# First expert stage: routing one step ahead, and the activation-table change moved to the fourth first-layer pair

### What is the reference?

```python
x = x + _L0_ffn_ref(_layernorm(x, axis=-1), Wm, bm, expert_emb, W1, b1, W2, b2, Wo, bo)

def _L0_ffn_ref(x, Wm, bm, expert_emb, W1, b1, W2, b2, Wo, bo):
    H, E, K = (8, 16, 2)                       # heads, experts, experts chosen
    h = x @ Wm + bm
    t = h.reshape(bs * L_ * H, HD)             # HD = 16
    logits = t @ expert_emb
    w = jax.nn.softmax(logits, axis=-1)
    topw, topi = jax.lax.top_k(w, K)
    hmid = jax.nn.gelu(jnp.einsum('td,edi->tei', t, W1) + b1, approximate=False)
    eo = jnp.einsum('tei,eio->teo', hmid, W2) + b2
    sel = jnp.take_along_axis(eo, topi[:, :, None], axis=1)
    comb = (sel * topw[:, :, None]).sum(axis=1)
    return comb.reshape(bs, L_, d) @ Wo + bo
```

### What does the change do?

In the order of a loop pass: the table change goes from n = 12 to n = 4. Both second-half combine groups of O and O's output projection are at n = 5 (they were at 0, 4 and 13). The layer norm of N is applied at 9, transposed at 10, copied at 12, projected at 13 and taken at 15 (they were at 24, 26, 27, 29 and 30), and N's routing logits and first top are at 27 and 28 of this pass (they were at 7 and 8 of the next). The rest of the top-2 chain of t is at 0, 7, 8, 12 and 16 (it was at 8, 12, 13, 16 and 19). `h_parts` has two buffers, and the first-layer weights are split in the memory of `prod`.

```diff
 scalar:
-                        if n == 12 and (live(t) or live(t.back(-1))):
+                        if n == 4 and (live(t) or live(t.back(-1))):
                             act.preload_act_table_set("natural_log_exp_and_others")
 vector:
+                choose_top(Step(0, 0))
...
+                        if n == 0 and live(N):
+                            stats_of(N)
+                        if n == 0 and live(t):
+                            key_first(t)
                         if n % 4 in (2, 3) and live(s):
                             weigh(s, u, n % 4 - 2)
-                        if n == 30 and live(t.back(-1)):
-                            take_h(t.back(-1))
                         if n == 5 and live(O):
...
                             dve.tensor_tensor(combT[:], misc[:], combA[:], ALU.add).then_inc(comb_ready, 1)
-                        if n == 5 and live(t.back(-1)):
-                            stats_of(t.back(-1))
+                        if n == 7 and live(t):
+                            mark_first(t)
+                        if n == 8 and live(O):
+                            add_y(O)
                         if n == 8 and live(t):
-                            choose_top(t)
-                            key_first(t)
-                        if n == 12 and live(t):
-                            mark_first(t)
-                        if n == 13 and live(t):
                             share_of(t)
                             top_second(t)
-                        if n == 15 and live(O):
-                            add_y(O)
+                        if n == 9 and live(N):
+                            normalise(N)
+                        if n == 12 and live(N):
+                            take_lnT(N)
+                        if n == 12 and live(t):
+                            key_second(t)
+                        if n == 15 and live(N):
+                            take_h(N)
                         if n == 16 and live(t):
-                            key_second(t)
-                        if n == 19 and live(t):
                             mark_chosen(t)
-                        if n == 24 and live(t.back(-1)):
-                            normalise(t.back(-1))
...
-                        if n == 27 and live(t.back(-1)):
-                            take_lnT(t.back(-1))
+                        if n == 28 and live(N):
+                            choose_top(N)
 tensor:
+                route_logits(Step(0, 0))
...
                             first_layer(M, n)
-                        if n % 4 in (1, 2):
-                            s, u = unit_before(M, n // 4)
-                            if live(s):
-                                second_layer(s, u, n % 4 - 1)
-                        if n == 0 and live(O):
+                        if n == 5 and live(O):
                             if live(t):
-                                pe.wait_ge(hT_ready, t.count(1, 1))
-                                pe.wait_ge(hhi_ready, t.count(1, 1))
+                                pe.wait_ge(shifted_ready, t.count(1, 1))
...
                             combine(O, 1, 0)
-                        if n == 4 and live(O):
                             combine(O, 1, 1)
-                        if n == 7 and live(t):
-                            route_logits(t, O)
-                        if n == 13 and live(O):
-                            project_out(O, t)
-                        if n == 17 and live(M):
+                        if n % 4 in (1, 2) and live(s):
+                            second_layer(s, u, n % 4 - 1)
+                        if n == 5 and live(O):
+                            project_out(O)
+                        if n == 10 and live(N):
                             if live(O):
                                 pe.wait_ge(y_added, O.count(1, 1))
                             if live(t):
                                 pe.wait_ge(shifted_ready, t.count(1, 1))
+                            transpose_input(N)
+                        if n == 13 and live(N):
+                            project_h(N)
+                        if n == 17 and live(M):
+                            if live(N):
+                                pe.wait_ge(hT_ready, N.count(1, 1))
+                                pe.wait_ge(hhi_ready, N.count(1, 1))
...
                             combine(M, 0, 0)
                         if n == 20 and live(M):
                             combine(M, 0, 1)
-                        if n == 23 and live(t):
+                        if n == 22 and live(t):
                             transpose_chosen(t, M)
-                        if n == 26 and live(N):
-                            transpose_input(N)
-                        if n == 29 and live(N):
-                            project_h(N)
+                        if n == 27 and live(N):
+                            route_logits(N)
```

More of the change, by code:

```diff
@@ L842, in experts_phase @@
         emb = sb("emb", [128, NH * NE])
-        w1_raw, w1_hi, w1 = sb("w1_raw", [128, NE * I]), sb("w1_hi", [128, NE * I], F32R), sb("w1", [128, NE * I], F32R)
+        w1 = sb("w1", [128, NE * I], F32R)
         w1_rows = sb("w1_rows", [128, 2])
@@ L851, in experts_phase @@
         xn, lnT = sb("xn", [128, GF, EMB]), sb("lnT", [128, TOK])
-        hT, h_parts = sb("hT", [128, TOK]), sb("h_parts", [128, 2, TOK], F32R)
+        hT, h_parts = sb("hT", [128, TOK]), sb("h_parts", [128, 2, 2, TOK], F32R)
         h_stack = [sb(f"h_stack{r}", [128, NH // 2, TOK], F32R) for r in range(2)]
@@ L860, in experts_phase @@
         prod = sb("prod", [128, 4, 2, TOK])
+        w1_raw = prod[:, 0, :, :].rearrange("p g n -> p (g n)")
+        w1_hi = prod[:, 1, :, :].rearrange("p g n -> p (g n)").bitcast(F32R)
         combA, combT = sb("combA", [128, TOK]), sb("combT", [128, TOK])
@@ L921, in step @@
                                 row = 64 * g + at
-                                sp.dma_start(raw_words(h_stack[r][row:row + D, :, :]), raw_words(h_parts[64 * g:64 * g + 64, part, :])) \
+                                sp.dma_start(raw_words(h_stack[r][row:row + D, :, :]), raw_words(h_parts[64 * g:64 * g + 64, r, part, :])) \
                                     .then_inc(stacked[r], 16)
@@ L939, in _ @@
             def _(pool):
-                pool.memset(w1_raw[:], 0.0).then_inc(zeroed, 1)
+                pool.memset(w1_raw, 0.0).then_inc(zeroed, 1)
                 pool.wait_ge(loaded, 16 * N_LOADS)
@@ L949, in step @@
                     pool.wait_ge(hT_ready, t.count(1, 1))
-                    need(pool, stacked[t.back(1).ring], t.back(1).half(96, 1) if not t.static or t.off > 0 else 0)
-                    pool.tensor_tensor(h_parts[:, 1, :], hT[:], h_parts[:, 0, :], ALU.subtract).then_inc(hlo_ready, 1)
+                    need(pool, stacked[t.ring], t.half(96))
+                    pool.tensor_tensor(h_parts[:, t.ring, 1, :], hT[:], h_parts[:, t.ring, 0, :], ALU.subtract).then_inc(hlo_ready, 1)
                     pool.wait_ge(xn_done, t.count(1, 1))
@@ L1022, in _ @@
                 dve.wait_ge(prepared, 1)
-                dve.tensor_copy(w1_hi[:], w1_raw[:]).then_inc(w1_split, 1)
+                dve.tensor_copy(w1_hi, w1_raw).then_inc(w1_split, 1)
                 dve.wait_ge(w1_split, 1)
-                dve.tensor_tensor(w1_raw[:], w1_raw[:], w1_hi[:], ALU.subtract).then_inc(w1_split, 1)
+                dve.tensor_tensor(w1_raw, w1_raw, w1_hi, ALU.subtract).then_inc(w1_split, 1)
                 dve.wait_ge(w1_split, 2)
-                dve.tensor_scalar(w1_raw[:], w1_raw[:], w1_rows[:, 1:2], None, ALU.mult).then_inc(w1_split, 1)
+                dve.tensor_scalar(w1_raw, w1_raw, w1_rows[:, 1:2], None, ALU.mult).then_inc(w1_split, 1)
                 dve.wait_ge(w1_split, 3)
-                dve.scalar_tensor_tensor(out=w1[:], in0=w1_hi[:], scalar=w1_rows[:, 0:1], in1=w1_raw[:], op0=ALU.mult, op1=ALU.add).then_inc(prepared, 1)
+                dve.scalar_tensor_tensor(out=w1[:], in0=w1_hi, scalar=w1_rows[:, 0:1], in1=w1_raw, op0=ALU.mult, op1=ALU.add).then_inc(prepared, 1)
                 SEQ_N = 9
@@ L1058, in take_h @@
                     dve.tensor_scalar(hT[:], misc[:], bm[:], None, ALU.add).then_inc(hT_ready, 1)
-                    need(dve, stacked[t.back(1).ring], t.back(1).half(96, 1) if not t.static or t.off > 0 else 0)
-                    dve.tensor_scalar(h_parts[:, 0, :], misc[:], bm[:], None, ALU.add).then_inc(hhi_ready, 1)
+                    need(dve, stacked[t.ring], t.half(96))
+                    dve.tensor_scalar(h_parts[:, t.ring, 0, :], misc[:], bm[:], None, ALU.add).then_inc(hhi_ready, 1)
                 def choose_top(t):
@@ L1108, in _ @@
                 take_h(Step(0, 0))
+                choose_top(Step(0, 0))
                 def step(t):
-                    M, O = t.back(1), t.back(2)
+                    M, O, N = t.back(1), t.back(2), t.back(-1)
                     for n in range(PAIRS):
                         s, u = unit_before(M, n // 4)
```

(25 more changed lines are left out.)

### What does the profiler show before the change?

One profiled execution on the slowest core, in us unless ns is written; L12 is line 12 of the kernel. 1 busy time (PEld: TensorE's weight loads), 2 busy tenths in 40 slices (PEclk: granted clock), 3 DMA queues, 4 the chain that ended last, 5 costly groups with the idle time before them and its releaser, 6 DMA issues. The chain is left out here.

```text
span 3524.6 us, 63975 instructions
## 1 busy us (share of the span) xinstructions
PE 2950.4 (84%) x17280; PEld 1668.6 (47%) x17280; DVE 2158.7 (61%) x5015; ACT 1858.7 (53%) x3702; POOL 962.5 (27%) x1530
## 2 busy tenths in 40 slices
PE   4778868999859999999578878876999959999997
PEld 2444435555412222222144444443555538888886
DVE  4776746666456666666455656554666646666664
ACT  2433426666548888888444545453666643333332
POOL 4333323333210000000265655552344310000000
PEclk9999979999969999999788888887999979999999
DMA  4434333334246556666254454442343420000001
GB/s 92 61 56 60 54 57 84 84 83 86 56 94 120 118 118 118 117 118 126 51 66 61 62 61 61 60 57 60 84 89 86 87 58 1 1 0 0 0 0 49
DMA packets 240144, 237.58 MB, mean 67 GB/s; under 512 B 154189, under 2 KB 208463, under 8 KB 235699
## 3 DMA queue, kind: packets, MB, share of 16 engines
q1 hardware_dynamic: 197555, 170.54, 26.1%
q0 software_dynamic: 42496, 65.92, 10.9%
HBM read 85.43 MB, written 8.39 MB: 27 GB/s over the span
## 5 line engine op out<-in xcount | busy, mean ns | idle before, releaser
L994 ACT ACTIVATE f_act_out<-f_hid 128x512 f32<-128x512 f32 x1024 | 528.8, 611 | 129.9 <-PE f_hid L1172 129.0
L447 ACT ACTIVATE c_probs<-c_bank 120x512 f32<-120x512 f32 x512 | 288.7, 590 | 300.1 <-PE c_bank L757 296.6
L587 DVE TENSOR_REDUCE c_negmax<-c_bank 128x4 f32<-128x480 f32 x512 | 317.8, 649 | 140.8 <-PE c_bank L744 140.6
L1378 ACT ACTIVATE f_silu<-f_bank 128x512 f32<-128x512 f32 x256 | 151.7, 598 | 350.6 <-PE f_bank L1505 350.4
L1048 DVE SCALAR_TENSOR_TENSOR f_prod<-f_exp,f_b,f_spread 128x512 f32<-128x512 f32 x256 | 188.8, 750 | 202.7 <-PE f_exp L1180 187.0
L1180 PE MATMUL f_exp<-f_act_out,f_w 128*32 128x512 f32 x2048 | 292.3, 645 | 1.1 <-ACT f_act_out L994 1.0
L587 DVE TENSOR_REDUCE a_negmax<-a_bank 128x4 f32<-128x512 f32 x256 | 169.8, 684 | 197.5 <-PE a_bank L744 196.3
L1172 PE MATMUL f_hid<-f_h_stack,f_w 50*128 50x512 f32 x1024 | 240.5, 502 | 55.5 <-ACT f_act_out L994 55.1
L757 PE MATMUL a_bank<-stacks_q_blocks,stacks_k_stack 96*128 96x512 f32 (+1 forms) x512 | 244.9, 490 | 41.2 <-DVE a_probs L602 32.5
L744 PE MATMUL c_bank<-stacks_k_blocks,stacks_q_hi 128*128 128x480 f32 x512 | 235.6, 462 | 50.9 <-DMA stacks_k_blocks<-c_k_parts 34.5
L334 POOL DMA_DIRECT2D a_k_placed<-a_k_parts x256 | 186.6, 736 | 267.0 <-DVE a_k_parts L545 267.0
(11 more groups left out here) (220 smaller groups left out, 5851.3 us busy)
## 6 DMA issues: line engine op xcount, KB each, us to landing
f_spread<-f_scratch SPq DMA_DIRECT2D x256, 256.0 KB, 8.3
stacks_k_stack<-c_k_parts POOLq DMA_DIRECT2D x192, 120.0 KB, 3.2
stacks_q_blocks<-a_q_parts SPq DMA_DIRECT2D x512, 32.0 KB
stacks_q_blocks<-c_q_parts SPq DMA_DIRECT2D x512, 32.0 KB
stacks_k_stack<-a_k_parts POOLq DMA_DIRECT2D x96, 128.0 KB, 4.2
f_h_stack<-f_h_parts SPq DMA_DIRECT2D x96, 128.0 KB, 13.8
stacks_q_blocks<-a_q_parts POOLq DMA_DIRECT2D x256, 32.0 KB, 4.5
stacks_q_hi<-c_q_parts SPq DMA_DIRECT2D x64, 128.0 KB
```

The lines of the kernel that those rows point to most:

```text
L447: act.activation(probs[:keys, n, :], scoreT_ps[n % 2][:keys, :], ACT.Exp, scale=scale).then_inc(probs_ready, 1)
L587: dve.tensor_reduce(out=negmax[:, B.ring, :].rearrange("p (j q) -> p j q", j=4)[:, :, g * G + b], in_=score_ps[n % 2][:, 0:4 * keys].rearr ...
L994: act.activation(act_out[:, k % 16, :], hid_ps[:, k % HID_BANKS, :], ACT.Gelu).then_inc(act_ready, 1)
```

### How fast was the old version?

| what | value |
|---|---|
| time, median of 3 runs | 3527.8 us (3527.04 to 3528.35) |
| the profiled execution: its own time | 3526.27 us |
| the profiled execution: its span | 3524.6 us, granted TensorE clock 0.920 |
| first expert stage: first and last Gelu start | 1010.0 and 1709.1 us |
| step period (routing Exp starts at 993.9 and, 15 steps later, at 1648.8 us) | 43.7 us |
| ScalarE in the stage: 1024 Gelus | 528.8 us busy, mean 611 ns of one; 8 in a row take 4.17 us |
| ScalarE idle before a Gelu, released by the first-layer matmul | 129.0 us in 189 waits |
| table change with its three activations, per step | 1292.41 to 1296.07 us |
| one group of 8 matmuls at full clock (second layer, combine, output) | 1.06, 1.06 and 1.16 us |
| granted clock 1290 to 1298, 1298 to 1300, 1300 to 1304, 1304 to 1306, 1306 to 1308 us | 1.00, 0.70, 0.50, 0.60, 1.00 |
| granted clock over 1641 to 1656 us (the step with a table change but no next step) | 1.00 in every us |
| VectorE: one 128x512 routing operation; residual add; four normalisations | 0.69; 0.68; 1.11 us |

### What was expected?

ScalarE and TensorE, both nearly full and sharing five banks, were taken to bound the stage. Saving 3.5 us per step less 1.8 us of new ScalarE wait nets 1.7, times 14 steps 24 us: 3504 us, range 3475 to 3532.

### What happened to the run time?

New time over old: 1.0206, so slower.

| | before | after |
|---|---|---|
| time, median | 3527.65 us | 3599.72 us (3595.31 to 3606.49, 4 runs) |
| ratio to before | 1 | 1.0206, 95% interval 1.0188 to 1.0224 |
| profiled execution: span, granted clock | 3524.6 us, 0.920 | 3600.4 us, 0.916 |
| first and last Gelu of the stage | 1010.0 and 1709.1 us | 1017.0 and 1787.5 us |
| mean of the last nine steps | 44.38 us | 48.97 us |

The change costs 72 us. A step is measured between starts of the routing Exp: before, (1648.79 - 1249.34) / 9; after, (1717.30 - 1276.58) / 9. In the two profiled executions the first table change of the stage starts at 980.7 and 981.3 us, and from its last Gelu to the end they take 1815.5 and 1812.9 us, so the loss lies in this stage.

The account below looks back on a forecast made before the run.

Parts of the forecast that it names:

- The table change would be filled and the clock held there: Under the table change, 3.3 us of extra groups cut TensorE's idle to about 0.3 us; clock held, 3.5 us per step saved.
- 2.7 us and three gaps of 0.35 us put down as 0.8: ScalarE's savings per step: 2.7 from the wait behind the table change, 0.8 from small gaps for combines and output projection.
- The step of 43.7 us: Stage step before the change: Gelus 33.4 us, table change 3.7, ScalarE's waits for first-layer matmuls 6.6.
- The added wait for the normalised input: At pair 10's transpose, TensorE ready about 10.7 us, waiting for VectorE until 12.7: idle 2.0 us.
- This wait would cost ScalarE 1.8 us and leave the clock as it was: Behind pair 10's new wait, ScalarE idles about 1.8 us with no clock loss counted, leaving net 1.7 us per step.
- the 1.76 us that kept the clock and the 2.19 us that lost it: TensorE idle times behind the table change before: 1.76 us in the one step keeping the clock, 2.19 us otherwise.
- The start of the stage would move by 0 to 2 us: At the beginning of the stage, the change was expected to shift the start by 0 to 2 us.
- The strongest way to the other side: If pair 10's 2.0 us wait loses the clock, 2.7 us per step return, about 3540 us; slower overall had chance 0.13.

### Why was the prediction wrong?

The forecast was 3504 us (3475 to 3532); the kernel takes 3599.7 us. **Main cause:** the new order makes TensorE wait for VectorE twice in every step, 2.75 to 2.85 us for the normalised input at pair 10 and 1.97 us for the products of the combine at pair 20. The TensorE clock goes to half behind the first wait in each of the last nine steps and behind the second in four of them, so the clock time that the change was to save is lost again: 8.0 us a step at half, against 6.8 in the kernel before. With both waits taken away and the rest of the change left, the clock stayed at 1.00 in those steps and the kernel took 3489.2 us: the two waits with their clock cost 110.6 us, and what the change was good for is worth 38 us; 110.6 - 38 is the 72 us measured.

How the 7.6 us that the two waits add to a step (48.97 against 41.38) divide is an estimate. With only the wait at pair 20 left, a step took 43.03 us with no time at half and 46.11 us with 6.8 us at half, so 1 us at half costs 0.4 to 0.5 us. The 8.0 us then cost 3.2 to 3.6 us a step, and the waits themselves some 4 us. The kernel before, with 6.8 us at half, lost about as much to the clock; the waits themselves are what is new.

- **The table change would be filled and the clock held there, 3.5 us a step: right in kind, somewhat high.** TensorE's idle time under it fell from 2.19 to 0.21 + 0.19 us. The kernel without the two new waits has steps of 41.38 us against 44.38, so the gain is 3.0 us. The two parts of the forecast, 2.7 us and three gaps of 0.35 us put down as 0.8, also don't add up as written: three such gaps are 1.05 us.
- **The step of 43.7 us was a mis-sized term.** It was taken from an interval that begins in the shorter fill of the pipeline (993.9 to 1027.45 us is 33.5 us); the steady step was 44.38 us, and ScalarE's waits in it 7.6 us rather than 6.6. This moved no conclusion.
- **The added wait for the normalised input would be 2.0 us: right place and cause, too small.** VectorE finished at 13.0 us behind the start of the table change (predicted 12.7), TensorE was ready at 10.2 (predicted 10.7), and it idled 2.85 us. Two errors of a few tenths on two long chains are added in a wait that is their difference.
- **This wait would cost ScalarE 1.8 us and leave the clock as it was: this step failed.** The prediction itself set 2.0 us between the 1.76 us that kept the clock and the 2.19 us that lost it, and then took the favourable side as the likelier. The clock was lost behind 2.85 us. ScalarE waited 3.91 and 3.00 us behind it, and taking that wait away alone gave 64 us back, 4.2 us a step. Filling it with extra matmuls gave 18 us: the clock then held behind pair 10 in seven of the last nine steps, but fell behind pair 20 in eight, and the wait for VectorE stayed. The Trainium skill says in "TensorE: Matmul & The Clock Gate", section "HAM oscillation — how this bites in real kernels", that a wait between bursts of matmuls in every round of a loop makes TensorE pay for the lower clock in every round. Its example has DMA waits of about 3 to 5 us; in this trace a wait of 2.75 to 2.85 us was enough in each of the last nine steps, with 1.93 us for the group of 8 matmuls behind it and 1.07 us for the one just before it.
- **Nothing was said of GpSimd or of pair 20: the term that was missing.** It failed the forecast as much as the step before: there 1.8 us a step were forecast and 4.2 measured, here nothing and 3.0. The sum priced VectorE's operations as they ran before, wherever they were put. With h taken 15 pairs earlier, GpSimd's adds run at the same time as VectorE's sum and product of the routing marks, which take 1.66 and 1.65 us, so the next products are late and the combine waits 1.97 us. Holding GpSimd's adds back until those operations are done, and nothing else, returned them to 0.69 us and gave 43 us, 3.0 us a step. The Trainium skill, "SBUF — State Buffer", section "SBUF: two separate sides", describes a port pair that VectorE operations with two SBUF inputs and GpSimd share, held by one for its whole instruction while the other blocks. The trace fits: the 1.66 us operation (1299.67 to 1301.33) was begun 1.11 us before GpSimd's add ended (1300.78) and ended 0.55 us after it. A row that could have warned stood before the change: the marking of the second choice took 1.19 us where such an operation takes 0.69, while GpSimd's multiplication ran (from 1296.40 us, for 1.06 us).
- **The start of the stage would move by 0 to 2 us: too small.** The first Gelu came 7.0 us later (1017.0 against 1010.0). Counted from the first routing Exp it came after 22.4 us, against 16.1 before. The same two operations take 1.64 and 1.63 us there, and behind them wT, the logits of the next step (2.04 us) and only then the first layer follow. With GpSimd's adds held back it was 20.5 us, with the norm earlier 20.2, with both 18.3: so each edit gives back about 2 us, and the last 2 us stay with the order that the change gave to the start.
- **The strongest way to the other side, 3540 us:** it named one half of the mechanism, the clock lost behind the new wait, at 2.7 us a step, but not the longer wait nor the second one. Its step would be 1.0 us longer than before; the measured one is 4.6 us longer.

### What carries over to other kernels?

When a piece moves in a program-ordered pipeline, list for each engine what now lies between the last input it waits for and the first consumer that waits for it, and compare with the time in which the other engine gets there; a difference of two long chains needs a margin, above all where it decides whether TensorE keeps its clock. Ask too what starts elsewhere because of the move: two adds on GpSimd that ran before beside one VectorE product, which kept its 0.75 us, more than doubled two other VectorE operations once they ran beside those. A gain in one place is kept only if the same order is free of new waits: here two pieces reordered on VectorE and one semaphore wait on GpSimd turn 2% slower into 1% faster.

### What did the runs show of the hardware?

The same wait does not always cost the same clock. In the kernel with only the wait at pair 20 left, TensorE idles 1.96 or 1.97 us there in each of the last nine steps. Behind it one step shows no fall, six a short one (mean clock of the step 0.96) and two about 7 us at half. Windows of that kernel, of the step without a fall and of one of the last two (us, busy time of each engine, then the granted clock, third from the end):

```profile
1543.00:1545.00 2.00, 2.00 (x19) 0.44 (x12) 0.75 (x1) 1.66 (x4) 0.00 (x0) 1.00 0.00 0
```

```profile
1496.00:1498.00 2.00, 2.00 (x14) 0.44 (x10) 0.69 (x1) 1.09 (x2) 0.00 (x0) 0.50 0.00 0
...
1500.00:1502.00 2.00, 2.00 (x12) 0.72 (x4) 0.66 (x1) 0.49 (x2) 0.00 (x0) 0.50 0.00 0
```

These two steps took 43.03 and 46.11 us. The last nine steps of the change fall in two groups in the same way: 48.3 to 48.7 us with 6.8 us at half, 49.8 to 49.9 us with 10.2. The spread from run to run can't be put down to this. The change spread over 11 us in four runs, but so did the kernel before in its 13 later runs, and the kernel with both edits, whose clock stays at 1.00 in those steps, over 8 us in four.

The slowdown by GpSimd was seen on VectorE operations that read two tensors from SBUF. Two products that read one of their inputs from PSUM took 1.57 us together beside GpSimd's add and 1.41 us elsewhere, and a reduction that reads one tensor took 0.63 us beside GpSimd's multiplication, where others of its shape take 0.69.
